# Macaron layer (FFN, linear attention, FFN): the first two tiles interleaved on TensorE, one load queue, seven buffers for x, transposes issued at another point

## The chip, the cores and the metric

One Trainium2 chip, all 8 cores. Each core computes two of the sixteen sequences by itself; nothing passes between cores. The metric is the device time in microseconds (us) of the slowest core; lower is better. TensorE (PE) multiplies matrices, VectorE (DVE) and ScalarE (ACT) do elementwise work, GpSimd (POOL) does small work and issues the casting loads, SyncE (SP) issues plain loads, stores and DMA transposes. "PEld" is TensorE's weight load.

## The reference, cut to what matters

```python
def _ffn(x, W_r, W_k, W_v, mu_r, mu_k):
    x_prev = concatenate([zeros, x[:, :-1, :]], axis=1)
    xr = mu_r * x + (1.0 - mu_r) * x_prev
    xk = mu_k * x + (1.0 - mu_k) * x_prev
    r = sigmoid(einsum('btc,dc->btd', xr, W_r))
    k = einsum('btc,dc->btd', xk, W_k)
    return r * einsum('btc,dc->btd', square(relu(k)), W_v)

# x: [16, 2048, 1024] f32
x = x + 0.5 * _ffn(_layernorm(x), W_r, W_k, W_v, mu_r, mu_k)
x = x + _attn(_layernorm(x), qkv_w, qkv_b, gate_w, gate_b, ln_g, ln_b)   # causal, elu+1, no softmax
x = x + 0.5 * _ffn(_layernorm(x), W_r, W_k, W_v, mu_r, mu_k)
```

## The kernel before

A core's 4096 rows are cut into 8 tiles of 512 rows (4 blocks of 128). The layer runs as 24 positions p: 0 to 7 the first FFN, 8 to 15 attention, 16 to 23 the second FFN, each over the same 8 tiles. Results go through DRAM (`y1s`, `y2s`), and each next stage reads them from there. Weights are f32 in DRAM (4.2 MB each) and cast to bf16 by the loads that POOL issues.

An FFN tile p on each engine:

- PE: K (64 matmuls, `pe_wx` L217, the first tile in `pe_first_k` L207), then R (64, `pe_xw` L225), then V (64, L225). Each of the 24 groups of 8 matmuls takes the next of 8 PSUM banks (`Banks.take`) and waits until the group 8 before it was read out.
- ACT: relu and square of K into `kaT` (L463, L466), which frees K's banks; tanh of R into `th` (L472), which frees R's banks; and for the tile after, the scaled shift `act_mix` (L448, 16 of them: 8 for K's input, 8 for R's). Where the next tile was prepared early, the first eight stand behind tanh 4 to 7, two after each; else all sixteen stand behind tanh 7.
- DVE: the mixing of the tile after (`v_mixing` L590, 16, each waiting for its `act_mix`, each `act_mix` for the mixing two before it); the gate (L633) that reads V's bank and frees it, 8 of them; the residual (L640), 4. It also prepares a coming tile: statistics (`v_stats` L543, a pair for each block, and L545), then the normalization (`v_normalize` L554) after POOL's rstd (L391, L394).
- SP: transposes of the normalized blocks `xn` into `xT` (L338, 4 per tile), loads of x for preparation into three buffers `xp` (L324), loads of x for the residual into three buffers `xr` (L330), stores (L379). All in one order written out in `sync_program`; an SP instruction that waits holds all behind it.

`prepared_at(m)` says at which position tile m is normalized: one ahead of it for tiles 1, 17 and the attention's, two ahead for the other FFN tiles. Transposes of tile n are issued in position n - 1 after `v_carry_in` (L580, L583: last column of the tile before is copied, which needs all 16 mixings of that tile), which opens `v_ffn`. Block 3 of a tile that is prepared two ahead is loaded behind these transposes; its statistics close `v_ffn`, and it is normalized in the next position.

At the start, POOL issues w_fk in 4 pieces, w_fr, w_fv; SP holds the loads of tile 1's x until w_fk has landed. In position n of 2 to 8 POOL's order has one or two half weights of the attention behind the rstd of tile n (`load_w_half`, L402).

`v_ffn` before, the part between preparation and gates:

```python
if mixes:
    banks.wait(v, ("K", p, 7))
    for i in range(8):
        v_mixing(v, n, i)
...
if mixes:
    banks.wait(v, ("R", p, 7))
for b in range(4):
    ...gate, mixing 8+g, gate, mixing, residual
```

Of the kernel before, what the change touches and what calls it, by code (L numbers as in the profile page):

```python
# [23 lines left out]
NXP = 3  # L24
# [65 lines left out]
def build_program():  # L90
# [52 lines left out]
    prod = RB[:, 30720:32768].bitcast(F32).rearrange("p (s t) -> p s t", s=2)  # L143
    xkT = RC[:, 0:4096].rearrange("p (c t) -> p c t", c=8)
# [11 lines left out]
    d_w = {n: S("d_" + n) for n in ("w_fr", "w_fv", "w_g", "w_k", "w_q", "w_v")}  # L156
    d_w0 = [S(f"d_w_fk{i}") for i in range(4)]
    d_w2 = {n: S("d2_" + n) for n in ("w_fk", "w_fr", "w_fv")}
    d_xp = [S(f"d_xp{i}") for i in range(NXP)]
    d_xr = [S(f"d_xr{i}") for i in range(NXR)]  # L160
    d_st = [S(f"d_st{i}") for i in range(NXR)]
    d_xT, v_xa, act_xa = S("d_xT"), S("v_xa"), S("act_xa")
# [7 lines left out]

    def x_block(n, b):

        if n == 0 and b < NXR:
            return xr[b], d_xr[b], 16
        q = 4 * n + b - NXR
        return xp[q % NXP], d_xp[q % NXP], 16 * (q // NXP + 1)
# [23 lines left out]
    def pe_first_k(t):  # L200
        ps = [banks.take(t, ("K", 0, jc)) for jc in range(8)]
        for cc in range(8):
            t.wait_ge(v_mix, cc + 1)
            if cc % 2 == 0:
                t.wait_ge(d_w0[cc // 2], 16)
            for jc in range(8):
                op = t.matmul(out=ps[jc][:], lhsT=wf1["k"][:, cc, jc * 128:(jc + 1) * 128],  # L207
                              rhs=xkT[:, cc, :], start=(cc == 0), stop=(cc == 7))
                if cc == 7:
                    banks.done(op, ("K", 0, jc))  # L210

# [17 lines left out]
    def pe_ffn(t, p):  # L229
        f = ffn_no(p)  # L230
        w, dw = (wf1, d_w) if p < NT else (wf2, d_w2)
        if p == 0:
            pe_first_k(t)
        else:
            if p == NT * 2:
                t.wait_ge(d_w2["w_fk"], 16)
            t.wait_ge(v_mix, 16 * f + 8)
            for jc in range(8):
                pe_wx(t, ("K", p, jc), w["k"], jc, xkT)
        if f % NT == 0:  # L240
            t.wait_ge(dw["w_fr"], 16)
        t.wait_ge(v_mix, 16 * f + 16)
        for g in range(8):
            pe_xw(t, ("R", p, g), w["r"], g, xrT)
        if f % NT == 0:
            t.wait_ge(dw["w_fv"], 16)
        t.wait_ge(act_ka, 8 * f + 8)
        for g in range(8):
            pe_xw(t, ("V", p, g), w["v"], g, kaT)
# [58 lines left out]
    def tensor_program(t):  # L308
        t.wait_ge(d_idb, 16)
        pe_first_transposes(t)  # L310
        for p in range(NPOS):
            if is_attn(p):
                pe_attn(t, p)
            else:
                pe_ffn(t, p)


    def load_xp(sy, q):
        n, b = divmod(q + NXR, 4)
        if n >= NPOS:  # L320
            return
        if q >= NXP:
            sy.wait_ge(v_norm, q + NXR - NXP + 1)
        sy.dma_start(out=xp[q % NXP][:], in_=source(n)[rows(n, b), :]).then_inc(d_xp[q % NXP], 16)  # L324
# [15 lines left out]

    def sync_program(sy):
# [5 lines left out]
        load_xp(sy, 0)  # L347
        sy.dma_start(out=cmask[:], in_=CM).then_inc(d_cm, 16)
        sy.wait_ge(d_w0[3], 16)
        for q in range(1, 1 + NXP):  # L350
            load_xp(sy, q)
        for p in range(NPOS):
            n, m = p + 1, p + 2
            if is_attn(p):
                for b in range(3):
                    load_xr(sy, 4 * p + b)
            if n < NPOS and prepared_at(n) == p:
                for b in range(4):
                    load_xp(sy, 4 * n + b)
            if is_attn(p):  # L360
                banks.wait(sy, ("V", p, 7))
            if n < NPOS:
                for b in range(4):
                    transpose_block(sy, n, b)
                if prepared_at(n) < p:
                    load_xp(sy, 4 * n + 3)
            if p and not is_attn(p):
                for b in range(3):
                    load_xr(sy, 4 * p + b)
            if m < NPOS and prepared_at(m) == p:  # L370
                for b in range(3):
                    load_xp(sy, 4 * m + b)
            for b in range(4):
                q = 4 * p + b
                if is_attn(p):
                    banks.evacuated(sy, ("AV", p, 2 * b + 1))
                else:
                    sy.wait_ge(vy.sem, 4 * ffn_no(p) + b + 1)
                sy.dma_start(out=target(p)[rows(p, b), :], in_=xr[q % NXR][:]).then_inc(d_st[q % NXR], 16)  # L379
                if b == 1:  # L380
                    load_xr(sy, 4 * p + 3)
        for s in range(NXR):
            sy.wait_ge(d_st[s], 16 * len(range(s, 4 * NPOS, NXR)))
# [15 lines left out]

    def load_w_half(g, name, h):  # L400
        w = W[name].rearrange("p (c d) -> p c d", c=8)
        g.dma_start(out=wa[name[2:]][:, 4 * h:4 * h + 4, :],  # L402
                    in_=w[:, 4 * h:4 * h + 4, :]).then_inc(d_w[name], 16)

    def gpsimd_program(g):
# [4 lines left out]
        for i in range(4):  # L410
            g.dma_start(out=wf1["k"][:, 2 * i:2 * i + 2, :],
                        in_=W["w_fk"].rearrange("p (c d) -> p c d", c=8)[:, 2 * i:2 * i + 2, :]
                        ).then_inc(d_w0[i], 16)
        pool_rstd(g, 0, 1, 4)
        load_w(g, "w_fr", wf1["r"], d_w["w_fr"])
        load_w(g, "w_fv", wf1["v"], d_w["w_fv"])
        g.dma_start(out=brep[:], in_=BVR).then_inc(d_brep, 16)
        for n in range(1, NPOS):
            pool_rstd(g, n)
            for i in {2: (0,), 3: (1,), 4: (2,), 5: (3, 4), 6: (5,), 7: (6,), 8: (7,)}.get(n, ()):  # L420
                load_w_half(g, ("w_g", "w_k", "w_q", "w_v")[i // 2], i % 2)
            if n == 2 * NT:
# [35 lines left out]
    def act_ffn(s, p):  # L458
        f, n = ffn_no(p), p + 1
        mixes = n < NPOS and not is_attn(n)  # L460
        for jc in range(8):
# [4 lines left out]
            s.activation(out=kaT[:, jc, :], in_=rl32[:, jc % 2, :], func=AF.Square,  # L466
                         scale=0.5).then_inc(act_ka, 1)
        for g in range(8):
            if f % NT:
                banks.evacuated(s, ("V", p - 1, g))  # L470
            ps = banks.wait(s, ("R", p, g))
            op = s.activation(out=th[:, g, :], in_=ps[:], func=AF.Tanh, scale=0.5)  # L472
            banks.release(op, ("R", p, g))
            if mixes and prepared_at(n) < p and g >= 4:
                act_mix(s, n, 2 * (g - 4))
                act_mix(s, n, 2 * (g - 4) + 1)
        if mixes:
            for i in range(8 if prepared_at(n) < p else 0, 16):
                act_mix(s, n, i)
        elif n < NPOS:  # L480
            act_affine(s, n)
# [42 lines left out]
    def scalar_program(s):  # L524
# [7 lines left out]
        for p in range(NPOS):  # L532
            if is_attn(p):
                act_attn(s, p)
            else:
                act_ffn(s, p)
# [48 lines left out]
    def v_mixing(v, n, i):  # L585
# [5 lines left out]
                               in1=u32[:, m % 2, :], op0=ALU.mult, op1=ALU.add).then_inc(v_mix, 1)  # L591

# [6 lines left out]

    def v_ffn(v, p):  # L600
# [3 lines left out]
        if mixes:  # L604
            v_carry_in(v, n)
# [3 lines left out]
        if later:  # L609
            v_stats(v, m, 0)  # L610
        if n < NPOS and prepared_at(n) < p:
            v_normalize(v, n, 3)
        if later:
            v_stats(v, m, 1)
            v_stats(v, m, 2)
        if later:
            for b in range(3):
                v_normalize(v, m, b)
        if mixes:
# [3 lines left out]
        elif n < NPOS:  # L623
            v_affine(v, n)
        if mixes:
            banks.wait(v, ("R", p, 7))
        for b in range(4):
            q = 4 * p + b
            for h in range(2):
                g = 2 * b + h  # L630
                banks.evacuated(v, ("R", p, g))
                ps = banks.wait(v, ("V", p, g))
                op = v.scalar_tensor_tensor(out=prod[:, h, :], in0=th[:, g, :], scalar=1.0, in1=ps[:],  # L633
                                            op0=ALU.add, op1=ALU.mult)
                banks.release(op, ("V", p, g))
                if mixes:
                    v_mixing(v, n, 8 + g)
            banks.evacuated(v, ("V", p, 2 * b + 1))
            v.wait_ge(d_xr[q % NXR], 16 * (q // NXR + 1))
            op = v.tensor_tensor(out=xr[q % NXR][:], in0=prod.rearrange("p s t -> p (s t)"),  # L640
                                 in1=xr[q % NXR][:], op=ALU.add)
            vy.done(v, op)
        if later:
            v_stats(v, m, 3)
# [179 lines left out]
```

## Time and profile before

| what | value |
|---|---|
| median of 3 runs (range) | 1435.96 us (1435.14 to 1436.81) |
| time of the profiled execution | 1436.85 us |
| its span on the slowest core | 1435.2 us (the 8 cores: 1427.0 to 1435.2) |
| PE busy | 1365.9 us, 95% |
| DVE, ACT, POOL busy | 841.8, 603.1, 119.2 us |
| HBM | 141.65 MB read, 50.33 MB written |

Times are from the start of the span. The time lies 1.65 us above the span: what lies around it. "Busy" of PE says little about lost time; the spacing of the groups of matmuls in PE's timeline says more.

### The profile page before, as it was taken

How to read it: one execution, taken by the hardware profiler on the slowest of the kernel's cores; microseconds unless marked ns; L12 is line 12 of the kernel's file. 1: busy time of each engine (PE TensorE's matmuls, PEld its weight loads, DVE VectorE, ACT ScalarE, POOL GpSimd, SP SyncE). 2: the span in 40 equal slices, each digit the busy share in tenths (PEclk: the TensorE clock that was granted, in tenths of full speed). 3: DMA queues.
4: the chain of work that ended last, by engine and by line, in shares of the span. 5: the costliest groups of instructions: out<-in, count | busy, mean ns of one | idle time of the engine just before them, and what ended most of it. 6: DMA issues, size and time to landing. Idle time of an engine off the chain costs nothing.

```text
span 1435.2 us, 20747 instructions; the slowest of 8 cores (1427.0 to 1435.2 us)
## 1 busy us (share of the span) xinstructions
PE 1365.9 (95%) x6608; PEld 623.5 (43%) x6608; DVE 841.8 (59%) x1406; ACT 603.1 (42%) x980; POOL 119.2 (8%) x215
## 2 busy tenths in 40 slices
PE   4859999899999999999999999999999999999998
PEld 2323443344344444444444444444444444444443
DVE  6385567555667664725516674653725777766652
ACT  3353556354623332323213241322433556655662
POOL 2100101011001010100100110010101011111000
PEclk9979999999999999999999999999999999999999
DMA  9856765777651434131311424233196665666431
GB/s 166 184 153 177 209 168 169 196 202 192 169 183 59 147 84 123 60 87 61 89 60 59 142 80 103 89 89 117 46 160 164 203 188 180 191 206 166 155 121 74
DMA packets 141322, 196.22 MB, mean 137 GB/s; under 512 B 102432, under 2 KB 102432, under 8 KB 139552
## 3 DMA queue, kind: packets, MB, share of 16 engines
q1 hardware_dynamic: 138624, 173.66, 40.0%
q0 software_dynamic: 2592, 21.23, 8.8%
q8 instruction: 55, 0.90, 0.3%
q14 instruction: 51, 0.42, 0.1%
HBM read 141.65 MB, written 50.33 MB: 134 GB/s over the span
## 4 chain that ended last, share of the span: by engine, by line
PE 72%; DVE 7%; DMA 7%; SPq 6%; issue 4%; ACT 2%; POOL 1%; DVEq 0%; ACTq 0%; POOLq 0%
PE ps L217 31%; PE ps L225 25%; PE ps L277 8%; PE ps L293 8%; SPq L338 6%; DMA xp<-x 4%; DVE xr L640 2%; DVE RC L590 2%; DVE bst L543 1%; DVE RB L633 1%; ACT RC L448 1%; DMA RB<-w_fk 1%; DMA xT<-xn 1%; DMA xr<-x 1%; POOL rstd L394 0%
## 5 line engine op out<-in xcount | busy, mean ns | idle before, releaser
L217 PE MATMUL ps<-xT,RA 128*128 128x512 bf16 x1536 | 333.1, 379 | 2.1 <-DVE xT L597 1.3
L448 ACT ACTIVATE RC<-xT,cder 128x512 f32<-128x512 bf16 x256 | 177.3, 719 | 221.1 <-DVE RC L590 154.3
L217 PEld LDWEIGHTS ps<-xT,RA 128*128 128x128 bf16 x1536 | 149.9, 98 | 184.1 <-issue 3.8
L590 DVE SCALAR_TENSOR_TENSOR RC<-xT,cols_s,RC 128x512 bf16<-128x512 bf16 x256 | 185.6, 748 | 49.1 <-ACT RC L448 49.1
L543 DVE BATCH_NORM_STATS2 bst<-xp 128x6 f32<-128x512 f32 x186 | 119.2, 683 | 155.1 <-DMA xp<-x 98.1
L493 ACT ACTIVATE RC<-ps,cder 128x512 f32<-128x512 f32 x64 | 43.9, 687 | 219.7 <-PE ps L217 219.7
L391 POOL TENSOR_SCALAR vare<-mv 128x1 f32<-128x1 f32 x96 | 36.8, 383 | 1193.8 <-DVE mv L545 1193.6
L225 PE MATMUL ps<-RB 128*128 128x512 bf16 x512 | 117.5, 390 | 14.0 <-ACT RC L472 13.4
L217 PE MATMUL ps<-RC,RB 128*128 128x512 bf16 x448 | 102.7, 386 | 24.8 <-DVE RB L633 24.8
L293 PE MATMUL ps<-RB,RC 128*128 128x512 bf16 x544 | 120.0, 379 | 0.0
L277 PE MATMUL ps<-RC,RB 128*128 128x512 bf16 (+3 forms) x640 | 119.0, 348 | 0.0
L225 PE MATMUL ps<-RB,RC 128*128 128x512 bf16 x512 | 111.8, 379 | 3.1 <-DMA RB<-w_fr 3.1
L633 DVE SCALAR_TENSOR_TENSOR RB<-RC,ps 128x512 f32<-128x512 f32 x128 | 87.6, 684 | 42.2 <-PE ps L225 29.9
L217 PE MATMUL ps<-RC,RA 128*128 128x512 bf16 x512 | 111.8, 379 | 0.0
L225 PE MATMUL ps<-RA,RC 128*128 128x512 bf16 x512 | 111.8, 379 | 0.0
L225 PE MATMUL ps<-RA,RB 128*128 128x512 bf16 x512 | 111.8, 379 | 0.0
L225 PE MATMUL ps<-RA,xT 128*128 128x512 bf16 x512 | 111.8, 379 | 0.0
L472 ACT ACTIVATE RC<-ps 128x512 f32<-128x512 f32 x128 | 74.2, 592 | 70.0 <-PE ps L225 70.0
L513 ACT CAST RC<-ps 128x512 bf16<-128x512 f32 x48 | 27.9, 583 | 152.8 <-PE ps L277 152.8
L463 ACT ACTIVATE RB<-ps 128x512 f32<-128x512 f32 x128 | 75.0, 586 | 32.1 <-PE ps L217 28.4
L466 ACT ACTIVATE RB<-RB 128x512 bf16<-128x512 f32 x128 | 80.6, 630 | 11.7
L277 PEld LDWEIGHTS ps<-RC,RB 128*128 128x128 bf16 x640 | 60.0, 98 | 58.3
(62 smaller groups left out, 1170.9 us busy)
## 6 DMA issues: line engine op xcount, KB each, us to landing
xr<-x SPq DMA_DIRECT2D x32, 512.0 KB, 5.7
y1s<-xr SPq DMA_DIRECT2D x32, 512.0 KB, 2.8
xp<-y1s SPq DMA_DIRECT2D x32, 512.0 KB, 3.5
xr<-y1s SPq DMA_DIRECT2D x32, 512.0 KB, 4.9
y2s<-xr SPq DMA_DIRECT2D x32, 512.0 KB, 3.3
xp<-y2s SPq DMA_DIRECT2D x32, 512.0 KB, 4.6
xr<-y2s SPq DMA_DIRECT2D x32, 512.0 KB, 5.5
y<-xr SPq DMA_DIRECT2D x32, 512.0 KB, 2.9
```

The lines of the kernel that those rows point to most:

```text
L217: op = t.matmul(out=ps[:], lhsT=w[:, cc, jc * 128:(jc + 1) * 128], rhs=act[:, cc, :], start=(cc == 0), stop=(cc == 7))
L225: op = t.matmul(out=ps[:], lhsT=act[:, cc, b * 128:(b + 1) * 128], rhs=w[:, cc, h * 512:(h + 1) * 512], start=(cc == 0), stop=(cc == 7))
L277: op = t.matmul(out=ps[:, lo:TT], lhsT=KT[:, cc, j * 128:(j + 1) * 128], rhs=qT[:, cc, lo:TT], start=(cc == 0), stop=(cc == 7))
L293: op = t.matmul(out=ps[h][:], lhsT=aT[:, j, b * 128:(b + 1) * 128], rhs=Vb[:, j, h * 512:(h + 1) * 512], start=(j == 4 * ti), stop=(j == l ...
L338: sy.dma_start(out=xT[:, :, X0 + b * 128:X0 + (b + 1) * 128], in_=xn[:, b, :], transpose=True).then_inc(d_xT, 16)
L448: s.activation(out=u32[:, m % 2, :], in_=xT[:, cc, X0 - 1:X0 - 1 + TT], func=AF.Identity, scale=om[:, cc:cc + 1]).then_inc(act_u, 1)
L463: op = s.activation(out=rl32[:, jc % 2, :], in_=ps[:], func=AF.Relu)
L466: s.activation(out=kaT[:, jc, :], in_=rl32[:, jc % 2, :], func=AF.Square, scale=0.5).then_inc(act_ka, 1)
L472: op = s.activation(out=th[:, g, :], in_=ps[:], func=AF.Tanh, scale=0.5)
L543: op = v.bn_stats(out=bst[:, b, h, :], in_=x[:, h * 512:(h + 1) * 512])
L590: v.scalar_tensor_tensor(out=dst[:, cc, :], in0=xT[:, cc, X0:X0 + TT], scalar=mu[:, cc:cc + 1], in1=u32[:, m % 2, :], op0=ALU.mult, op1=AL ...
L633: op = v.scalar_tensor_tensor(out=prod[:, h, :], in0=th[:, g, :], scalar=1.0, in1=ps[:], op0=ALU.add, op1=ALU.mult)
```

## The change

Tile 0 and 1 run on PE as K0, R0, K1, V0, R1, V1. R0 goes through the weight in the order in which its four pieces arrive. Relu of K0 goes to `th` first, all eight, then the squares. Tile 1's squares go to a buffer of their own, `ka1`.

One load queue: POOL issues w_fk in 4 pieces, x of tile 1 (4 blocks), w_fr in 4 pieces, w_fv.

Seven buffers for x in the FFNs (four more, in memory that the stage leaves free): SP issues x of tile p + 3 in position p, behind the loads for the residual. In the FFNs `v_carry_in` of the tile after next stands right behind mixing 15, the tile p + 2 is prepared whole at the start of `v_ffn` (in positions 0 and 16, where both p + 1 and p + 2 have to be prepared, p + 2 comes after the mixings and ahead of the gates), and its transposes are issued at the end of position p, between store 2 and store 3. `act_mix` 0 to 7 stand behind tanh 2 to 5. The half weights go one to a position, the last two later. The last block's residual and store go in two halves.

The core of the diff ("..." marks what is left out):

```diff
+    xs1 = [RA[:, 24576 + 2048 * i:26624 + 2048 * i].bitcast(F32) for i in range(4)]
+    xs2 = [RB[:, 2048 * i:2048 * (i + 1)].bitcast(F32) for i in range(4)]
...
+            elif n <= NT:
+                home = (xs_s[0:4] + xp_s)[(4 * (n - 1) + b) % 7]
+            elif n <= 2 * NT:
+                home = xp_s[(4 * (n - 1) + b) % NXP]
+            else:
+                home = (xs_s[4:8] + xp_s)[(4 * (n - 2 * NT - 1) + b) % 7]
...
     def tensor_program(t):
         pe_first_transposes(t)
-        for p in range(NPOS):
+        pe_first_k(t)
+        pe_first_r(t)
+        pe_k(t, 1)
+        pe_v(t, 0)
+        pe_r(t, 1)
+        pe_v(t, 1)
+        for p in range(2, NPOS):
...
+    def load_x(sy, n, b):
+        x, loaded, _, prior = x_home[n, b]
+        if prior:
+            sy.wait_ge(v_norm, 4 * prior[0] + prior[1] + 1)
+        elif n == 2 * NT + 1 and b == 0:
+            banks.wait(sy, ("QK", 2 * NT - 1, 4 * NTS - 5))
...
+    def sync_ffn(sy, p):
+        m = p + 2
+        if p:
+            for b in range(3):
+                load_xr(sy, 4 * p + b)
+        if p in (0, 2 * NT):
+            if p:
+                for b in range(3):
+                    load_x(sy, m, b)
+            for b in range(4):
+                transpose_block(sy, p + 1, b)
+            for b in range(3 if p else 0, 4):
+                load_x(sy, m, b)
+        if p + 3 < NPOS and prepared_at(p + 3) == p + 1:
+            for b in range(4):
+                load_x(sy, p + 3, b)
+        if p == 0:
+            for b in range(4):
+                transpose_block(sy, m, b)
+        store(sy, p, 0)
+        store(sy, p, 1)
+        load_xr(sy, 4 * p + 3)
+        store(sy, p, 2)
+        if p and transposes:
+            for b in range(4):
+                transpose_block(sy, m, b)
+        if p < NPOS - 1:
+            store(sy, p, 3)
+        else:
+            last_store(sy)
...
     def gpsimd_program(g):
+        load_w_pieces(g, "w_fk", wf1["k"])
         pool_rstd(g, 0, 1, 4)
-        load_w(g, "w_fr", wf1["r"], d_w["w_fr"])
+        for b in range(4):
+            g.dma_start(out=x_block(1, b)[0], in_=X[rows(1, b), :]).then_inc(d_x1[b], 16)
+        load_w_pieces(g, "w_fr", wf1["r"])
         load_w(g, "w_fv", wf1["v"], d_w["w_fv"])
...
+    def act_first_two(s):
+        act_first_ka(s)
+        for i in range(8):
+            act_mix(s, 1, i)
+        for g in range(8):
+            act_tanh(s, 0, g)
+        for i in range(8, 16):
+            act_mix(s, 1, i)
+        act_ka_of(s, 1)
...
     def v_mixing(v, n, i):
+        if i == 15 and n + 1 < NPOS and not is_attn(n + 1):
+            v_carry_in(v, n + 1)
...
     def v_ffn(v, p):
         if n < NPOS and prepared_at(n) == p:
             for step in range(4):
                 v_prep(v, n, step)
             banks.wait(v, ("K", p, 7))
             for i in range(8):
                 v_mixing(v, n, i)
+            if p == 0:
+                banks.wait(v, ("R", p, 7))
+                for i in range(8, 16):
+                    v_mixing(v, n, i)
+            for step in range(4):
+                v_prep(v, m, step)
+        else:
+            if later:
+                for b in range(4):
+                    v_stats(v, m, b)
+                for b in range(4):
+                    v_normalize(v, m, b)
```

## Rows read from the trace of the kernel before

**Rows 1.** What PE waited for: engine, line, releaser: us in total, times, longest.

```profile
PE ps L217 <- DVE RB L633: 24.8, 19, 16.1
PE ps L225 <- ACT RC L472: 13.4, 7, 4.4
```

**Rows 2.** PE's timeline, first FFN: start, length, what, [idle before <-releaser].

```profile
22.62 16.13 PE L207 MATMUL ps<-RC,RB 128*128 128x512 bf16 x64 [3.17 <-DVE RC L590]
41.84 13.97 PE L225 MATMUL ps<-RB,RC 128*128 128x512 bf16 x64 [3.09 <-DMA RB<-w_fr]
56.42 13.97 PE L225 MATMUL ps<-RB 128*128 128x512 bf16 x64 [0.61 <-DMA RB<-w_fv]
86.45 16.64 PE L217 MATMUL ps<-RC,RB 128*128 128x512 bf16 x64 [16.05 <-DVE RB L633]
...
136.71 13.98 PE L217 MATMUL ps<-RC,RB 128*128 128x512 bf16 x64
...
409.97 41.60 PE L217 MATMUL ps<-xT,RA 128*128 128x512 bf16 x192
```

**Rows 3.** The same timeline, second FFN.

```profile
1097.18 13.98 PE L217 MATMUL ps<-RC,RA 128*128 128x512 bf16 x64
...
1138.62 13.98 PE L217 MATMUL ps<-RC,RA 128*128 128x512 bf16 x64
...
1414.89 13.98 PE L225 MATMUL ps<-RA,RB 128*128 128x512 bf16 x64
```

**Rows 4.** A table of stretches: us, busy by engine, granted clock, DMA share, GB/s.

```profile
78.00:90.00 12.00, 3.55 (x9) 1.32 (x10) 10.99 (x16) 7.40 (x11) 0.00 (x0) 0.50 0.37 131
```

**Rows 5.** The timeline of SP's queue: issuing time of loads and transposes.

```profile
27.77 39.56 SPq L324 DMA_DIRECT2D xp<-x  x7
...
103.33 12.98 SPq L338 DMA_TRANSPOSE xT<-xn  x4
...
243.12 17.49 SPq L338 DMA_TRANSPOSE xT<-xn  x4
...
1190.16 5.39 SPq L338 DMA_TRANSPOSE xT<-xn  x4
```

**Rows 6.** Timeline: ACT's first mix behind the transposes of tiles 2 and 5.

```profile
118.65 1.34 ACT L448 ACTIVATE RC<-xT,cder 128x512 f32<-128x512 bf16 x2 [6.24 <-DMA xT<-xn]
...
244.51 0.82 POOL L402 DMA_DIRECT2D RA<-w_q  x1
264.38 1.33 ACT L448 ACTIVATE RC<-xT,cder 128x512 f32<-128x512 bf16 x2 [13.22 <-DMA xT<-xn]
```

**Rows 7.** The transposes of one undisturbed tile (tile xT, 1187 to 1200 us).

```profile
DMA to landing us min/median/max: 3.1/3.3/3.3
```

**Rows 8.** Timeline of DVE at the start.

```profile
34.83 0.18 DVE L583 COPY xT<-xT 128x8 bf16<-128x8 bf16 x1
...
46.35 1.29 DVE L543 BATCH_NORM_STATS2 bst<-xp 128x6 f32<-128x512 f32 x2 [11.33 <-DMA xp<-x]
...
56.84 1.29 DVE L543 BATCH_NORM_STATS2 bst<-xp 128x6 f32<-128x512 f32 x2 [8.90 <-DMA xp<-x]
```

**Rows 9.** Timeline of DVE: statistics, normalization, and one that waits for POOL.

```profile
59.13 1.28 DVE L543 BATCH_NORM_STATS2 bst<-xp 128x6 f32<-128x512 f32 x2
...
60.64 0.79 DVE L554 TENSOR_SCALAR xn<-xp,mv,rstd 128x1024 bf16<-128x1024 f32 x1
...
66.12 0.81 DVE L554 TENSOR_SCALAR xn<-xp,mv,rstd 128x1024 bf16<-128x1024 f32 x1 [0.85 <-POOL rstd L394]
```

**Rows 10.** Timeline of ACT and DVE in position 16: first mix, first and last gate.

```profile
1125.56 1.32 ACT L448 ACTIVATE RC<-xT,cder 128x512 f32<-128x512 bf16 x2
...
1132.72 0.68 DVE L633 SCALAR_TENSOR_TENSOR RB<-RC,ps 128x512 f32<-128x512 f32 x1
...
1145.97 0.68 DVE L633 SCALAR_TENSOR_TENSOR RB<-RC,ps 128x512 f32<-128x512 f32 x1
```

**Rows 11.** Timeline of DVE, the end: the last residual.

```profile
1429.83 1.23 DVE L640 TENSOR_TENSOR xr<-RB,xr 128x1024 f32<-128x1024 f32 x1 [0.17 <-DVE RB L633]
```

More of the change, by code:

```diff
@@ L155, in build_program @@
     d_cols, d_idb, d_cm, d_brep = S("d_cols"), S("d_idb"), S("d_cm"), S("d_brep")
-    d_w = {n: S("d_" + n) for n in ("w_fr", "w_fv", "w_g", "w_k", "w_q", "w_v")}
-    d_w0 = [S(f"d_w_fk{i}") for i in range(4)]
+    d_w = {n: S("d_" + n) for n in ("w_fv", "w_g", "w_k", "w_q", "w_v")}
+    d_w0 = {n: [S(f"d_{n}{i}") for i in range(4)] for n in ("w_fk", "w_fr")}
     d_w2 = {n: S("d2_" + n) for n in ("w_fk", "w_fr", "w_fv")}
     d_xp = [S(f"d_xp{i}") for i in range(NXP)]
+    d_xs = [S(f"d_xs{i}") for i in range(8)]
+    d_x1 = [S(f"d_x1_{i}") for i in range(4)]
     d_xr = [S(f"d_xr{i}") for i in range(NXR)]
     d_st = [S(f"d_st{i}") for i in range(NXR)]
+    d_last = S("d_last")
     d_xT, v_xa, act_xa = S("d_xT"), S("v_xa"), S("act_xa")
@@ L210, in pe_first_k, with pe_first_r @@
                     banks.done(op, ("K", 0, jc))
+    def pe_first_r(t):
+        ps = {}
+        for cc in range(8):
+            t.wait_ge(v_mix, 8 + cc + 1)
+            if cc % 2 == 0:
+                t.wait_ge(d_w0["w_fr"][cc // 2], 16)
+            for g in range(8):
+                b, h = divmod(g, 2)
+                if cc == 0:
+                    ps[g] = banks.take(t, ("R", 0, g))
+                op = t.matmul(out=ps[g][:], lhsT=xrT[:, cc, b * 128:(b + 1) * 128],
+                              rhs=wf1["r"][:, cc, h * 512:(h + 1) * 512], start=(cc == 0), stop=(cc == 7))
+                if cc == 7:
+                    banks.done(op, ("R", 0, g))
     def pe_wx(t, key, w, jc, act, act_half=0):
@@ L339, in transpose_block, with store, last_store, sync_attn @@
                      transpose=True).then_inc(d_xT, 16)
+    def store(sy, p, b):
+        q = 4 * p + b
+        if is_attn(p):
+            banks.evacuated(sy, ("AV", p, 2 * b + 1))
+        else:
+            sy.wait_ge(vy.sem, 4 * ffn_no(p) + b + 1)
+        sy.dma_start(out=target(p)[rows(p, b), :], in_=xr[q % NXR][:]).then_inc(d_st[q % NXR], 16)
+    def last_store(sy):
+        p, b = NPOS - 1, 3
+        x = xr[(4 * p + b) % NXR]
+        for h in range(2):
+            sy.wait_ge(vy.sem, 4 * ffn_no(p) + b + 1 + h)
+            sy.dma_start(out=target(p)[rows(p, b), h * 512:(h + 1) * 512],
+                         in_=x[:, h * 512:(h + 1) * 512]).then_inc(d_last, 16)
+    def sync_ffn(sy, p):
[14 more added lines that the diff above has]
+                load_x(sy, p + 3, b)
+        transposes = m < NPOS and prepared_at(m) == p
+        if p == 0:
[12 more added lines that the diff above has]
+            last_store(sy)
+    def sync_attn(sy, p):
+        n = p + 1
+        for b in range(3):
+            load_xr(sy, 4 * p + b)
+        for b in range(4):
+            load_x(sy, n, b)
+        banks.wait(sy, ("V", p, 7))
+        for b in range(4):
+            transpose_block(sy, n, b)
+        if not is_attn(n):
+            for b in range(4):
+                load_x(sy, n + 1, b)
+        store(sy, p, 0)
+        store(sy, p, 1)
+        load_xr(sy, 4 * p + 3)
+        store(sy, p, 2)
+        store(sy, p, 3)
     def sync_program(sy):
@@ L346, in sync_program @@
         load_xr(sy, 2)
-        load_xp(sy, 0)
+        load_x(sy, 0, 3)
         sy.dma_start(out=cmask[:], in_=CM).then_inc(d_cm, 16)
-        sy.wait_ge(d_w0[3], 16)
-        for q in range(1, 1 + NXP):
-            load_xp(sy, q)
         for p in range(NPOS):
-            n, m = p + 1, p + 2
             if is_attn(p):
[L355 to L381, printed above, removed]
+                sync_attn(sy, p)
+            else:
+                sync_ffn(sy, p)
         for s in range(NXR):
-            sy.wait_ge(d_st[s], 16 * len(range(s, 4 * NPOS, NXR)))
+            sy.wait_ge(d_st[s], 16 * len(range(s, 4 * NPOS - 1, NXR)))
+        sy.wait_ge(d_last, 32)
     def pool_rstd(g, n, first=0, end=4):
@@ L419, in gpsimd_program @@
             pool_rstd(g, n)
-            for i in {2: (0,), 3: (1,), 4: (2,), 5: (3, 4), 6: (5,), 7: (6,), 8: (7,)}.get(n, ()):
+            if 2 <= n <= NT:
+                i = n - 2
+                if i == 4:
+                    banks.wait(g, ("V", 1, 7))
+                if i == 6:
+                    g.wait_ge(v_norm, 4 * NT + 4)
                 load_w_half(g, ("w_g", "w_k", "w_q", "w_v")[i // 2], i % 2)
+            if n == NT:
+                banks.wait(g, ("K", NT - 1, 7))
+                load_w_half(g, "w_v", 1)
             if n == 2 * NT:
@@ L456, in act_affine, with act_first_ka, act_ka_of @@
                          bias=bcol[:, cc:cc + 1]).then_inc(act_xa, 1)
-    def act_ffn(s, p):
-        f, n = ffn_no(p), p + 1
-        mixes = n < NPOS and not is_attn(n)
+    def act_first_ka(s):
+        for jc in range(8):
+            ps = banks.wait(s, ("K", 0, jc))
+            op = s.activation(out=th[:, jc, :], in_=ps[:], func=AF.Relu)
+            banks.release(op, ("K", 0, jc))
+        for jc in range(8):
+            banks.evacuated(s, ("K", 0, jc))
+            s.activation(out=kaT[:, jc, :], in_=th[:, jc, :], func=AF.Square,
+                         scale=0.5).then_inc(act_ka, 1)
+    def act_ka_of(s, p):
         for jc in range(8):
@@ L531, in scalar_program @@
             act_mix(s, 0, i)
-        for p in range(NPOS):
+        act_first_two(s)
+        for p in range(1, NPOS):
             if is_attn(p):
@@ L608, in v_ffn @@
                 v_prep(v, n, step)
[L609 to L619, printed above, removed]
             banks.wait(v, ("K", p, 7))
@@ L622, in v_ffn @@
                 v_mixing(v, n, i)
-        elif n < NPOS:
-            v_affine(v, n)
-        if mixes:
+            if p == 0:
[4 more added lines that the diff above has]
+                v_prep(v, m, step)
+        else:
+            if later:
+                for b in range(4):
+                    v_stats(v, m, b)
+                for b in range(4):
+                    v_normalize(v, m, b)
+            if mixes:
+                banks.wait(v, ("K", p, 7))
+                for i in range(8):
+                    v_mixing(v, n, i)
+            elif n < NPOS:
+                v_affine(v, n)
+        if mixes and p:
             banks.wait(v, ("R", p, 7))
         for b in range(4):
-            q = 4 * p + b
             for h in range(2):
                 g = 2 * b + h
[L631 to L636, printed above, removed]
-                    v_mixing(v, n, 8 + g)
[L638 to L644, printed above, removed]
+                v_gate(v, p, g)
+                if mixes and p:
+                    v_mixing(v, n, 8 + g)
+                if p == NPOS - 1 and b == 3:
+                    v_last_residual(v, h)
+            if p < NPOS - 1 or b < 3:
+                v_residual(v, p, b)
     def v_den(v, p):
```

130 lines of the change are left out of this document (82 added, 48 removed).

## The prediction

> **What bounds the kernel now.** PE is busy for 95% of the span, so I read what it waited for first, then its timeline, and only then the engines behind the waits. The list of waits [rows 1] has two large entries: K groups that wait for DVE's gates of the tile before (24.8 us in all, one of them 16.1) and V groups that wait for ACT's tanh (13.4 us). Both are waits for a PSUM bank. The timeline tells where. Groups of 64 matmuls that nothing holds follow each other at 13.81 us, so an FFN tile costs 41.44 us: in the second FFN position 17 starts 41.44 us after position 16 and the last V group lies just where seven tiles put it, so no time is lost there [rows 3]. The first FFN loses in two places [rows 2]. K0 starts at 22.62 and K2 at 136.71, which is 114.1 us for two tiles, 31.2 over their price: K0 runs in part at a low rate (16.13), R0 and V0 wait for their weights, K1 waits 16.05 and then takes 16.64 instead of 13.81; the granted clock was 0.50 in the stretch from 78 to 90 us [rows 4], which is the lower level, 1.2 GHz, behind a pause of 16 us. From K2 to the attention's first group at 409.97 it is 273.3 us for six tiles, 24.6 over 6 x 41.44.
>
> The cause in tiles 2 to 7 shows in SP's queue: the four transposes of a tile take 12.98 or 17.49 us to issue there, against 5.39 in the second FFN [rows 5]. The long ones are those that meet half weights on POOL's queue. ACT's first mix stands at 118.65 and 264.38 [rows 6], 15.3 and 21.3 us behind the first transpose (one half weight in flight, then two); undisturbed it is 5.39 and 3.3 for the last one's landing [rows 5, 7], some 8. A late mix makes the gates late, and these free the next K's banks.
>
> **The change, part by part.**
>
> *First two tiles.* Nothing up to K0 moves, and K0 ends at 38.8. In the one queue x of tile 1 comes behind w_fk, which had landed at 27.8 (SP's next load waited for it [rows 5]). w_fr landed 14.1 us later and w_fv 14.6 after that [rows 2]. Four blocks of x are 2.1 MB, half a weight's 4.2, so 7 us: x1 at 34.8, w_fr at 49, w_fv at 63 to 65. R0 eats w_fr by pieces; the last quarter of its matmuls (3.5 us) starts at 49 at the earliest, and its eight banks at once have to be freed by eight relus, up to 2 us. R0 ends near 54.3, against 55.8 before.
>
> DVE is free for tile 1 at 35.0 (the carry copy [rows 8]). One block's statistics take 1.51 and a normalization 0.72, the last one 0.85 more for POOL [rows 9]: first block normalized at 38.8, last at 44.9. Now the term that decides. The transposes start at 39, with w_fr and w_fv in flight on POOL's queue up to about 65. Nearest rows: 21.3 us with two half weights in flight for 16 of them, 15.3 with one, 8 with none. Here the weights are there all the time, so I take 23, a little over the longest row: landed at 62. Eight mixings take 7.2 (the first mix to the first gate [rows 10]), tanh of R0 stands behind them and frees the banks: K1 at 69.3, after a pause of 15 us. K1 then costs 16.5 as before, V0, R1 and V1 13.8 each, as their inputs are there: w_fv at 65, x2 after it (POOL's queue is then empty), so DVE prepares tile 2 from about 80 to 90, the gates of V0 run behind V0's groups, and R1's banks are free by the time it needs them. What is queued behind `v_prep` on DVE is these gates and the stores, and they hold nothing before 127. K2 at 69.3 + 16.5 + 41.4 = 127.2, against 136.7: **-9.5 us**. Bounds: with undisturbed transposes landed at 50 K1 starts at 57.2 and K2 at 113 (-23); with the transposes held until w_fv is in, K2 at 132 (-5).
>
> *Tiles 2 to 7.* The statistics now open the position, x being there a tile ahead, and only then comes POOL's half weight: four times 1.51 and the rstd are some 7 to 8 us behind the carry, while the transposes start at the carry, by then issued (5.39). The steady state, from K(p) on: carry about 3, transposes landed at 11 to 12, normalization of p + 2 until 15, mixes behind tanh 2 at 13.8 + 5.2 = 19, eight of them by 27; the first gate is wanted at 29.3. Even transposes that take 21 us would end at 24, the mixings at 31, and that is inside the 4.1 us that the gates may be late: in position 16 the last gate ends at 1146.65 and the eighth K group wants the bank at 1138.62 + 12.09 = 1150.7 [rows 3, 10]. So all the excess goes: **-24.6 us**. Bound: half of it stays if one wait of each pair does (-12). The half weights of w_v now wait for x of tile 8 and for K7; V of the attention wants them 41 us later, and a half takes some 7 (half of 14.1): nothing.
>
> *Attention.* Same code and order; 687.2 us from 409.97 to 1097.18 stay. x of tile 17 now goes into SP's queue behind the last QK group, ahead of the stores of tile 15. A block on that queue took 18.6 us beside a weight (27.77 to 46.35 [rows 5, 8]). What could be late is the residual block 3 of tile 15, whose banks K16 wants only with its seventh group, 10 us in. I take 0; up to +5.
>
> *Position 16.* Here the change costs time. ACT has no mix of tile 17 ahead of tanh 7, so the mixings start at 1125.6 as before and the first gate could follow at 1132.7 [rows 10]. But now the whole preparation of tile 18 stands between them on DVE: 4 x 1.51, 2 x 0.72, 0.85 and twice 0.8, that is 9.9 us [rows 9]. Behind it wait the eight gates, the mixings 8 to 15 and the residuals, and for the gates K17's banks. The last gate shifts from 1146.65 to 1156.5, 5.8 us over what K17's eighth group can bear, and the wait adds 0.2: **+6.0 us**. The first group waits 4.7; the low clock after that is hidden, since the gates set the pace. Bounds: 0 if ACT and DVE got their work done earlier for a reason that I don't see, +8 with a slow clock on top. Positions 18 to 23 gain nothing, since they lose nothing now.
>
> *The end.* The last residual (1.23 [rows 11]) is halved and so is the last store: 0.6 off DVE and about 0.4 off the store, **-1.0** (-0.5 to -1.8).
>
> Sum: -9.5 - 24.6 + 6.0 - 1.0 = -29.1. The profiled execution took 1436.85, so 1407.8; it lies 0.9 above the median of the runs, so **1407**.
>
> **The rivals.**
>
> 1. The transposes of tile 1 are hardly disturbed. For it: w_fr now comes in pieces and x lies in the same queue. Against: both long rows have just this pairing. K2 at 113 to 118 instead of 127: 1395.
>
> 2. The transposes wait for the weights outright. In the trace SP's queue got two blocks of x (1.05 MB, as much as four transposes) through between 27.77 and 56.84, while weights were in flight [rows 5, 8]: 29 us. From 39 that is 68, or some 2 us after w_fv at 65. K1 at 74, K2 at 132: 1412. The Trainium skill, "DMA: Bandwidth & Descriptors", section "Queues, rings and completion order", says that each DMA engine goes round the rings and drains one packet of one before it turns to the next; by that rule a queue of small pieces gets little beside a queue of large ones, and the time would be this rival's 1412. The trace agrees as to the direction: a block took 18.6 us beside a weight.
>
> 3. Tiles 2 to 7 keep part of their loss. The first two tiles leave DVE late (the gates of V1 end some 10 us into K2), and half weights still meet some transposes. Half of 24.6 stays: 1419.
>
> 4. K17 loses nothing, because the mixings of tile 17 come earlier than the trace lets me see: 1401.
>
> 5. Slower: x three tiles ahead, four blocks of 0.5 MB in each position, collides with the transposes of every FFN tile. It decides once the gates come more than the 4.1 us late that the banks bear. If each of positions 17 to 23 then loses 4.1, as tiles 2 to 7 do now (24.6 / 6), that is +28.7, and the first FFN keeps its 24.6: 1437 - 9.5 + 28.7 + 6 - 1 = 1461. Against it: the second FFN makes the same transfers per tile today and its transposes take 5.39.
>
> That the change doesn't do what it says would look like rival 3 in full: the loads are ahead but nobody starts sooner; 1431.
>
> **How the numbers follow.** Forecast 0.46 (1407, its own range 1402 to 1411), rival 1 0.22, rival 2 0.11, rival 3 0.11, rival 4 0.04, rival 5 0.03, nothing moved 0.03. The range takes in rivals 1, 2 and 3, with 1391 for an early K2 and an end at its better bound, and 1420 for rival 3. A measurement of this kernel can tell some 0.2%, 3 us, from no change. Only rival 5 and part of the last case are above 1433: faster 0.95, same 0.02, slower 0.03.
>
> **What would show it.** K1 starts at 69 in PE's timeline (57: rival 1; 74: rival 2) and K2 at 127. From K2 on, K groups are 41.44 us apart up to the attention, and the attention's first group stands at 376. In SP's queue transposes take 5 to 6 us to issue in all FFN tiles from 3 on. In position 16 (its K at 1063), statistics and normalizations of tile 18 stand between the mixings and the first gate, K17 starts 46 us after K16 and lasts until 61 after it, where it would be 55.3 undisturbed. The prediction is wrong if K17 starts 41.4 us after K16, or if V groups still wait for tanh.

## The result, and the profile after

The changed kernel takes 1419.6 us (median of 4 runs) against 1436.4: ratio 0.9868 (95% interval 0.9827 to 0.9908). The forecast was 1407, its range 1391 to 1420, so the way is right and the gain came out smaller: 19.1 us between the two profiled executions (1436.85 and 1417.72), where the sum had 29.1. One of the four runs (1440.3) was in the slow state, in which the cores of one die ran at a lower clock (0.97 against 0.99); the ratio leaves it out, and the other three took 1412.3, 1417.7 and 1421.5 us.

PE's timeline on the slowest core, to be held against [rows 2, 3]:

```profile
span 1416.2 us, 20770 instructions; the slowest of 8 cores (1404.3 to 1416.2 us)
```

```profile
23.06 16.43 PE L228 MATMUL ps<-RC,RB 128*128 128x512 bf16 x64 [3.17 <-DVE RC L718]
39.33 15.38 PE L243 MATMUL ps<-RB,RC 128*128 128x512 bf16 x64
73.22 15.26 PE L253 MATMUL ps<-RC,RB 128*128 128x512 bf16 x64 [18.51 <-DVE RC L718]
88.31 13.98 PE L261 MATMUL ps<-RB 128*128 128x512 bf16 x64
102.12 13.98 PE L261 MATMUL ps<-RB,RC 128*128 128x512 bf16 x64
115.94 7.07 PE L261 MATMUL ps<-RB,RA 128*128 128x512 bf16 x32
129.28 9.33 PE L261 MATMUL ps<-RB,RA 128*128 128x512 bf16 x32 [6.27 <-ACT RC L580]
138.44 13.98 PE L253 MATMUL ps<-RC,RB 128*128 128x512 bf16 x64
...
387.08 41.60 PE L253 MATMUL ps<-xT,RA 128*128 128x512 bf16 x192
...
1072.53 13.98 PE L253 MATMUL ps<-RC,RA 128*128 128x512 bf16 x64
...
1118.77 16.41 PE L253 MATMUL ps<-RC,RA 128*128 128x512 bf16 x64 [4.63 <-DVE RB L733]
...
1162.65 13.98 PE L253 MATMUL ps<-RC,RA 128*128 128x512 bf16 x64
...
1397.47 13.98 PE L261 MATMUL ps<-RA,RB 128*128 128x512 bf16 x64
```

The starts give the account of the 19.1 us, stretch by stretch (the slowest core of each execution, which is core 4 before and core 3 after):

| stretch | before | after | difference | forecast |
|---|---|---|---|---|
| start to K0 | 22.62 | 23.06 | +0.4 | 0 |
| K0 to K2 | 114.09 | 115.38 | +1.3 | -9.5 |
| K2 to attention | 273.26 | 248.64 | -24.6 | -24.6 |
| attention | 687.21 | 685.45 | -1.8 | 0 |
| K16 to K18 | 82.88 | 90.12 | +7.2 | +6.0 |
| K18 to V23 | 234.83 | 234.82 | 0 | 0 |
| V23 to the end of the span | 20.31 | 18.73 | -1.6 | -1.0 |
| around the span | 1.65 | 1.52 | -0.1 | 0 |

One row holds nearly all of the miss. In the timeline of SP, POOL, ACT and DVE between K0 and K2 on that core:

```profile
39.32 24.03 SPq L383 DMA_TRANSPOSE xT<-xn  x4
...
65.71 1.33 ACT L545 ACTIVATE RC<-xT,cder 128x512 f32<-128x512 bf16 x2 [19.49 <-DMA xT<-xn]
...
87.80 12.99 SPq L383 DMA_TRANSPOSE xT<-xn  x4
...
92.37 1.09 POOL L492 DMA_DIRECT2D RA<-w_g  x1
...
100.89 3.83 SPq L392 DMA_DIRECT2D y1s<-xr  x2
...
111.19 0.33 SPq L375 DMA_DIRECT2D xr<-x  x1
...
115.86 1.23 DVE L741 TENSOR_TENSOR xr<-RB,xr 128x1024 f32<-128x1024 f32 x1 [12.55 <-DMA xr<-x]
...
127.26 1.39 ACT L545 ACTIVATE RC<-xT,cder 128x512 f32<-128x512 bf16 x2 [15.49 <-DVE RC L718]
```

Tile 1's transposes crawl beside the weights (24 us to issue, landed at 65.7). Then tile 2's transposes meet the first half weight (13 us to issue); store 0 stands behind them in SP's queue, the load of residual block 3 waits for that store, VectorE waits 12.55 us for the block, and behind this residual stand the statistics of tile 3, the mixings of tile 2, ACT's mixes and tanh of R1, for which V1 waits 6.27 us. The second half of V1 then takes 9.33 instead of 7. Seven cores escape most of it: there V1 waits 1.4 us at most, K2 starts at 126.8 to 130.6, on this one at 138.4, and the time is that of the slowest core. Their spans are 1404 to 1409 us.

The half weight goes out beside these transfers on all eight cores. On six the transposes take 6.8 to 8.7 us to issue, and the load of block 3 goes out 8.5 to 10.2 us after the first store; on core 4 they take 14.95, but the load goes out 3.3 us after the store. Only on core 3 are both long: 12.99 for the transposes, 10.3 from the store (100.89) to the load (111.19).

### The profile page after: what moved, and what is told of

Same layout as the page of the kernel before. It is cut to its first block, busy times and chain, and to the rows that moved or that the text cites. A ratio compares the mean times of both kernels' runs of the same rounds, so it can differ in the third digit from the quotient of the medians.

```text
span 1416.2 us, 20770 instructions; the slowest of 8 cores (1404.3 to 1416.2 us)
## 1 busy us (share of the span) xinstructions
PE 1361.7 (96%) x6608; PEld 625.2 (44%) x6608; DVE 843.1 (60%) x1407; ACT 604.0 (43%) x980; POOL 118.1 (8%) x222
## 4 chain that ended last, share of the span: by engine, by line
PE 88%; DVE 4%; SPq 3%; DMA 2%; ACT 2%; issue 1%; POOL 0%; DVEq 0%; ACTq 0%; POOLq 0%
PE ps L253 37%; PE ps L261 35%; PE ps L330 8%; PE ps L314 8%; SPq L383 2%; DVE bst L671 2%; DVE RC L718 1%; ACT RC L545 1%; DMA xr<-x 1%; DMA y1s<-xr 1%; PE ps L341 0%; DMA xT<-xn 0%; POOL rstd L478 0%; ACT RC L580 0%; DVE xn L682 0%
## 5 line engine op out<-in xcount | busy, mean ns | idle before, releaser
L475 POOL TENSOR_SCALAR vare<-mv 128x1 f32<-128x1 f32 x96 | 32.4, 337 | 1102.5 <-DVE mv L673 1102.4
L330 PE MATMUL ps<-RB,RC 128*128 128x512 bf16 x544 | 120.0, 379 | 0.0
L253 PE MATMUL ps<-RC,RB 128*128 128x512 bf16 x448 | 99.1, 383 | 18.5 <-DVE RC L718 18.5
L261 PE MATMUL ps<-RB 128*128 128x512 bf16 x448 | 97.8, 379 | 0.0
L261 PE MATMUL ps<-RB,RC 128*128 128x512 bf16 x448 | 97.8, 379 | 0.0
L568 ACT ACTIVATE RB<-ps 128x512 f32<-128x512 f32 x120 | 71.2, 593 | 59.6 <-PE ps L253 59.3
L873 DVE SCALAR_TENSOR_TENSOR xr<-ps,rden,xr 128x512 f32<-128x512 f32 x64 | 44.9, 748 | 73.7 <-PE ps L330 42.8
L741 DVE TENSOR_TENSOR xr<-RB,xr 128x1024 f32<-128x1024 f32 x63 | 77.0, 1222 | 19.3 <-DMA xr<-x 16.4
```

Source lines behind the costliest of these rows:

```text
L253: op = t.matmul(out=ps[:], lhsT=w[:, cc, jc * 128:(jc + 1) * 128], rhs=act[:, cc, :], start=(cc == 0), stop=(cc == 7))
L261: op = t.matmul(out=ps[:], lhsT=act[:, cc, b * 128:(b + 1) * 128], rhs=w[:, cc, h * 512:(h + 1) * 512], start=(cc == 0), stop=(cc == 7))
L330: op = t.matmul(out=ps[h][:], lhsT=aT[:, j, b * 128:(b + 1) * 128], rhs=Vb[:, j, h * 512:(h + 1) * 512], start=(j == 4 * ti), stop=(j == l ...
L568: op = s.activation(out=rl32[:, jc % 2, :], in_=ps[:], func=AF.Relu)
L873: op = v.scalar_tensor_tensor(out=y, in0=ps[:], scalar=rden[:, b:b + 1], in1=y, op0=ALU.mult, op1=ALU.add)
```

## The experiments

Each is the named kernel with the edit shown; "..." marks what is left out. Runs of the kernel before on the same chip are the base of each ratio. The lines shown are those of the slowest core, if no other is named.

**Position 16.**

```diff
             for step in range(4):
                 v_prep(v, n, step)
+            if p:
+                for step in range(4):
+                    v_prep(v, m, step)
             banks.wait(v, ("K", p, 7))
```

(and only position 0 keeps it behind the mixings)

> The changed kernel, with one edit: in position 16 the preparation of tile 18 stands ahead of tile 17's mixings on VectorE, where it waits for nothing but ScalarE, and no longer between mixings and gates. Theory (the preparation holds the gates, and these the banks of K17): the 4.63 us wait before K17 and its slow pace (16.41 for 64 matmuls) go, K17 starts 41.44 us after K16 and K18 82.9 after it instead of 90.1: 6.5 to 7.2 us off every core. Rival (x of tile 18 or the transposes of tile 17 come too late for the early preparation, so that it holds the mixings instead): K18 more than 86 us after K16, less than half of the gain.

Measured 1407.0 us (1404.5 to 1414.8), ratio 0.9811 (0.9777 to 0.9845). PE's timeline:

```profile
1069.16 13.98 PE L253 MATMUL ps<-RC,RA 128*128 128x512 bf16 x62
...
1110.60 13.98 PE L253 MATMUL ps<-RC,RA 128*128 128x512 bf16 x63
...
1152.04 13.98 PE L253 MATMUL ps<-RC,RA 128*128 128x512 bf16 x63
```

K17 and K18 are 41.44 us apart, 82.88 from K16 to K18 against 90.12: the wait is gone and the preparation of tile 18 finds room ahead of the mixings. The loss in position 16 is the place of these four steps. That is 7.2 us of the 10.7 between the slowest spans (1416.2 and 1405.5); the rest is a milder outlier, core 0 here, where V1 waits 3.36 us and K2 starts at 134.9.

**The first half weight.**

```diff
                 i = n - 2
+                if i == 0:
+                    g.wait_ge(d_xT, 64 * 2)
```

> The changed kernel, with one edit: POOL issues the first half weight (w_g) only once the four transposes of tile 2 have landed. Theory (on some cores a half weight in flight stretches these transposes, the first store and the load of residual block 3 behind them come late, and V1 then waits for tanh): transposes of tile 2 take 5 to 7 us to issue instead of 13, the 12.55 us wait of the residual for block 3 falls to under 6, V1 waits on no core, K2 starts at 127 to 129 on all of them; the slowest core is at 1406 to 1410, that is 4 to 10 us less. Rival (the store and load chain is late by itself, since the store waits behind four transposes in any case, or reads of other cores make it late): V1 still waits 2 us or more on the slowest core, time within 3 us of the changed kernel's.

Measured 1411.1 us (1410.5 to 1412.9), ratio 0.9832 (0.9817 to 0.9848). Tile 2's transposes and the wait for the block, in the timeline:

```profile
87.90 6.85 SPq L383 DMA_TRANSPOSE xT<-xn  x4
...
110.33 1.23 DVE L743 TENSOR_TENSOR xr<-RB,xr 128x1024 f32<-128x1024 f32 x1 [6.09 <-DMA xr<-x]
```

V1 waits 0.8 us on one core, 0.4 on another and not at all on six; K2 starts at 127.1 to 130.9 on all eight. The slowest span is 1408.9 instead of 1416.2: the outlier was this half weight. The waits carry this, and not the time by itself, as the interval of the ratio overlaps that of the changed kernel (0.9827 to 0.9908).

**w_fv behind tile 1's transposes.**

```diff
-        load_w(g, "w_fv", wf1["v"], d_w["w_fv"])
...
             pool_rstd(g, n)
+            if n == 1:
+                g.wait_ge(d_xT, 64)
+                load_w(g, "w_fv", wf1["v"], d_w["w_fv"])
```

> The changed kernel, with one edit: w_fv (and the bias rows behind it) is issued only once the four transposes of tile 1 have landed, so that after w_fr nothing of POOL's queue is in flight beside them. Theory (the transposes starve beside the weights; that is why they were landed at 65.7 and K1 began at 73.2): they land at 53 to 57, K1 starts at 60 to 64, w_fv lands about 14 us after its issue, near 70, in time for V0 at 76: K2 8 to 13 us earlier than in the changed kernel, 1395 to 1402 where no later wait eats it. Rival A (the transposes are slow by themselves at this point, not by the weight): K1 at 70 or later, nothing gained. Rival B (w_fv then comes too late for V0, or x of tile 2 does for the gates): K1 early but V0, R1 or V1 wait, K2 within 4 us of the changed kernel's.

Measured 1406.4 us (1404.6 to 1413.5), ratio 0.9814 (0.9781 to 0.9847), above the 1395 to 1402 of the theory. On the slowest core:

```profile
38.84 10.97 SPq L383 DMA_TRANSPOSE xT<-xn  x4
...
73.77 19.56 SPq L383 DMA_TRANSPOSE xT<-xn  x4
```

```profile
59.22 15.52 PE L253 MATMUL ps<-RC,RB 128*128 128x512 bf16 x63 [4.67 <-DVE RC L720]
...
116.95 8.76 PE L261 MATMUL ps<-RB,RA 128*128 128x512 bf16 x31 [7.68 <-ACT RC L582]
...
125.55 13.98 PE L253 MATMUL ps<-RC,RB 128*128 128x512 bf16 x63
```

K1 starts 14 us earlier, as the theory says. On seven cores K2 follows at 112.6 to 118.1 and their spans are 1390 to 1396; this one waits 7.7 us in V1. Its second transposes take 19.56 us to issue, and the chain of the changed kernel follows: VectorE waits 14.2 us for residual block 3. They do not lie beside w_fv, which was issued at 52.1 and took 20.6, so was in at 72.7; the first half weight, issued at 78.3, does lie beside them. The span of 1403.0 is the time.

**The kernel before, with the half weights late.**

```diff
             for i in {2: (0,), 3: (1,), 4: (2,), 5: (3, 4), 6: (5,), 7: (6,), 8: (7,)}.get(n, ()):
+                g.wait_ge(d_xT, 64 * n)
                 load_w_half(g, ("w_g", "w_k", "w_q", "w_v")[i // 2], i % 2)
```

> The kernel before, with one edit: each half weight of the attention is issued only once the transposes that it met have landed; three buffers, old order. Theory (what stretched tiles 2 to 7 of the first FFN is the half weight beside the transposes, not the buffers or the place of the transposes): the transposes take 5 to 7 us to issue in tiles 2 to 8, and 15 to 24 us of the 24.6 between K2 and the attention go: 1412 to 1421. Rival (the chain of the old order, block 3 loaded behind the transposes and normalized before the mixings, is too long for 41.44 us by itself): the issue times fall but 10 us or more of the 24.6 stay, 1422 to 1432.

Measured 1408.7 us, ratio 0.9811 (0.9794 to 0.9829), which is below the range that was expected.

```profile
103.76 5.36 SPq L338 DMA_TRANSPOSE xT<-xn  x4
```

```profile
131.17 13.98 PE L217 MATMUL ps<-RC,RB 128*128 128x512 bf16 x64
...
379.81 41.60 PE L217 MATMUL ps<-xT,RA 128*128 128x512 bf16 x192
```

From K2 to the attention it is 248.64 us, with three buffers and the old order: all of the 24.6 is gone. K2 starts at 126.7 to 131.2 on the eight cores, against 128.2 to 136.7 in the kernel before, since the first disturbance fell into tile 1's V group too. One line does in these six tiles what the whole change does, and without the loss in position 16. It also brings K2 to where the changed kernel has it on seven cores (126.8 to 130.6): as the changed kernel has them, the interleaved first tiles and the one queue gain next to nothing over this line. What they can give shows only with w_fv and the first half weight held back (K2 at 114.6 to 117.8, the last run but one).

**The changed kernel, with the half weights put back on the transposes.**

```diff
                 i = n - 2
+                if n < NT:
+                    g.wait_ge(v_carry, n + 1)
```

> The changed kernel, with one edit that puts the disturbance back: the half weights of tiles 3 to 7 are issued when the carry copy of the same tile is done, which is when SP issues that tile's transposes. Theory of the prediction (the new order has room: transposes that take 21 us still end in time for the gates): transposes take 11 to 13 us to issue again, and from K2 to the attention it is still 248.6 us. Rival (only the timing of the half weights was worth anything, buffers and order give no room): the six tiles take 255 us or more, with waits of K for gates or V for tanh as before the change.

One run: 1412.4 us. The transposes of tiles 3 to 7 take 11.1 to 11.7 us to issue, as most did in the kernel before, and no group of PE is held up by it:

```profile
182.61 11.51 SPq L383 DMA_TRANSPOSE xT<-xn  x4
```

```profile
133.07 13.98 PE L253 MATMUL ps<-RC,RB 128*128 128x512 bf16 x64
...
381.71 41.60 PE L253 MATMUL ps<-xT,RA 128*128 128x512 bf16 x192
```

Again 248.64. So the two cures are separate: without the disturbance the old order is fast enough, and with it the new order (more buffers, earlier statistics and transposes, mixes behind tanh 2) has room for 11 us of issuing. In the changed kernel either would have done. Which of its three parts gives the room was not tried.

**The three edits together.**

> The changed kernel with the edits of the three runs before it together: tile 18 prepared ahead of tile 17's mixings, the first half weight behind tile 2's transposes, w_fv behind tile 1's. Theory (three separate losses that add up): K1 at 59 to 60, V1 waits on no core, K2 at 112 to 118 on all cores, K17 41.4 us after K16; slowest core 1386 to 1391, time 1387 to 1393, against 1404 to 1421 for each edit alone and for the changed kernel. Rival (with w_fv late, w_fv itself lies beside tile 2's transposes, so that the store and load chain behind them still makes V1 wait): K2 at 120 or later on some core, 1394 to 1403.

Measured 1396.6 us, ratio 0.9694 (0.967 to 0.9718). The rival held in part: V1 waits 1.6 to 5.0 us on all eight cores, K2 is at 117.2 to 124.6. But the reason isn't w_fv, which was in at 75.4 on the slowest core, when the transposes began (75.3; 9.4 to 12.2 us to issue on the eight). The load of residual block 3 lies beside the half weight that has just been let go, and took 12.5 us on core 0:

```profile
89.70 0.61 POOL L492 DMA_DIRECT2D RA<-w_g  x1 [8.60 <-DMA xT<-xn]
...
90.98 0.33 SPq L375 DMA_DIRECT2D xr<-x  x1
...
102.77 1.23 DVE L745 TENSOR_TENSOR xr<-RB,xr 128x1024 f32<-128x1024 f32 x1 [10.78 <-DMA xr<-x]
```

**The half weight behind that load, too.**

```diff
                     g.wait_ge(d_xT, 64 * 2)
+                    g.wait_ge(d_xr[0], 32)
```

> The kernel of the three edits, with the first half weight held a little longer: until the residual block 3 of tile 0 is loaded, too. Theory (in the run before, that load lay beside the half weight and took 12.5 us, the residual waited 10.8 for it on VectorE, and the statistics of tile 3, the mixings of tile 2 and so tanh of R1 stood behind it): the load takes 5 to 7 us, V1 waits under 1 us on all cores, K2 at 113 to 118, slowest core 1385 to 1390, time 1387 to 1392. Rival (the residual is late because its store comes first and frees the buffer, whatever is in flight): V1 still waits 2 us or more on most cores, time within 2 us of 1396.6.

Measured 1390.0 us (1389.0 to 1391.1), ratio 0.9678 (0.9662 to 0.9694). V1 waits on no core, K2 is at 114.6 to 117.8, the spans lie within 1385.3 to 1388.5. The residual's wait on the slowest core is 2.1 us. The transposes of tile 2 are hardly quicker than in the run before (8.3 to 11.3 us), so it was the load that made V1 wait.

```profile
59.76 16.72 PE L253 MATMUL ps<-RC,RB 128*128 128x512 bf16 x64 [5.24 <-DVE RC L723]
...
117.76 12.47 PE L253 MATMUL ps<-RC,RB 128*128 128x512 bf16 x57
```

**Is the interleaving needed?** The kernel before with late half weights, and

```diff
-        sy.wait_ge(d_w0[3], 16)
-        for q in range(1, 1 + NXP):
-            load_xp(sy, q)
...
+        g.wait_ge(v_norm, 4)
+        for b in range(3):
+            g.dma_start(out=xp[(1 + b) % NXP][:], in_=X[rows(1, b), :]).then_inc(d_x1[b], 16)
         load_w(g, "w_fr", wf1["r"], d_w["w_fr"])
```

> The kernel before with the half weights late (as in the run of that) and one part of the change: three blocks of x of tile 1 go into POOL's queue between w_fk and w_fr. PE's order stays K0, R0, V0, K1, the rest is the old kernel's. It asks whether the interleaving of the first two tiles is worth anything beside the place of these loads. Theory A (the loads' place is what counts; V0 between R0 and K1 fills the time in which the transposes of tile 1 crawl beside the weights): R0 starts at 49 to 51 when w_fr is there, V0 ends near 78, the transposes have landed at 63 to 66, K1 starts at 77 to 80 with less than 2 us of waiting, K2 at 118 to 122; time 1397 to 1402. Theory B (the interleaving is needed): K1 starts at 84 or later as before, K2 at 126 to 131, time 1406 to 1411, no better than the half weights alone.

Measured 1403.5 us, ratio 0.973 (0.967 to 0.979). K2 is at 123.6 to 127.0, between the two theories. The reason shows in SP's queue and in PE's timeline:

```profile
39.77 23.09 SPq L329 DMA_DIRECT2D xp<-x  x4
63.03 7.46 SPq L343 DMA_TRANSPOSE xT<-xn  x4
```

```profile
81.94 16.61 PE L222 MATMUL ps<-RC,RB 128*128 128x512 bf16 x64 [6.97 <-DVE RB L639]
```

With three buffers block 3 of tile 1 can only be loaded on SP's queue beside the weights, and the transposes stand behind the loads there. The place of x in the queue brings 3 to 5 us even so (K2 and the time against the run with late half weights, which was on another chip). Whether it would bring the rest with a fourth buffer and without the interleaving wasn't tried; the interleaving by itself was not run alone.

## Why the prediction was right or wrong

*Tiles 2 to 7, -24.6:* right to 0.1, and the transposes take 5.3 to 6.5 us to issue in the tiles from 3 on. But those 5.3 to 6.5 us show that in the changed kernel the transposes of these tiles no longer met a half weight, so its 24.6 needs no slack. The slack argument (transposes of 21 us would still do) holds for 11 to 12 us, as the colliding run shows; more wasn't tried. What I did not see: I had named the half weight as the cause and then credited three parts of the change with the cure at once. The late half weights alone bring it.

*First two tiles, -9.5 against +1.3 on the slowest core:* this is the step that failed. "I take 23 ... landed at 62": it was 65.7, and K1 started at 73.2 instead of 69.3. That this is the weights' doing is shown by the run with w_fv late: 11 us to issue, K1 at 59. The larger part is the sentence that what stands behind the preparation of tile 2 on VectorE "holds nothing before 127". I followed DVE's queue and not SP's: store 0 behind four transposes, residual block 3 behind store 0, DVE behind that. V1 lost 8.7 us with the slow clock (138.44 - 115.94 - 13.81; the granted clock was 0.51 from 129.3 to 134.0). So K1's later start costs 3.5, V1 8.7, and K1 itself took 1.4 less than the 16.5 of the sum: 10.8 together, which is the miss. The half weight that meets these transposes stood in rival 3 as a remark, without a price.

On seven cores K2 came at 126.8 to 130.6, close to the 127.2 of the sum. But the 136.7 that I took it from was the worst core of the kernel before, where K2 starts at 128.2 to 136.7. Core by core K2 came 0.9 to 6.2 us earlier on seven (4.0 in the middle) and 10.3 later on the eighth, so -9.5 was met on no core: I held a typical core after against the worst of eight before.

*Position 16, +6.0:* the hold by the preparation is right, size 7.2 on this core (6.4 to 7.4 on the eight). K17's wait of 4.63 is the 4.7 of the sum; K17 then took 2.4 more than its 13.81 (16.41, less the overlap of its end), where the sum had 1.3. Wrong is "the low clock after that is hidden, since the gates set the pace": PE waits for no gate after the first, the granted clock was 0.50 from 1118.7 to 1123.0 and 0.91 in the 4 us behind, and that set the pace.

*Attention:* -1.8 and not 0; of the waits at the start of its second tile (1.31 and 0.40 us before, at 476 and 477) 0.24 is left. Why is open.

*The end:* -1.6, within its bounds.

*Rivals:* rival 1 is refuted (K1 at 57). Rival 2 (K1 at 74, the transposes held until w_fv is in) is the nearest by K1's start, 73.2; w_fv was in at 60.0, not 65, and the transposes landed 5.7 us later, so whether they crawl at a steady pace or nearly stand until the weights are in stays open. Its price of 1412 leaves out V1's wait. On the eight cores K1 starts at 69.3 to 73.2, so the forecast's 69.3 was the best of them. 3, 4 and 5 did not occur. The Trainium skill, "DMA: Bandwidth & Descriptors", section "Queues, rings and completion order", says that each DMA engine goes round the rings and drains a whole packet of one before it turns to the next. The trace agrees as to the direction: as the trace counts packets, the transposes went in packets of 256 bytes and the weights in packets of 4096 to 16384, and tile 1's transposes took 24.0 us to issue beside the weights and 11.0 with w_fv late. That the size of the packets is the reason is not shown by any run.

*The range:* 1419.6 lies inside it by 0.4 us, and by luck. The upper end of 1420 stood for rival 3, which did not occur; what brought the time there was the chain behind tile 2's transposes on one core, and the three runs of the ratio spread over 9 us, each with another slowest core, where I had said that 3 us could be told apart.

## What to carry to other kernels

Before adding buffers to hide a slow transfer, look at what lies beside it in the other queue, and try to move that: here one wait on POOL in the kernel before was worth 27 us, more than the 17 to 19 of the whole rewrite. When an instruction is moved past others in an in-order queue, follow each thing that the queue holds after it (a store, and the load that waits for the store's buffer) to the engine that needs it. And with several cores, price the worst core and the typical one apart, each against its like before: V1 waited on four cores not at all, on three for 0.2 to 1.4 us and on one for 6.3, and that one was the time of the kernel.

## What the runs showed of the hardware

Where transfers of SP's queue and weights of POOL's queue were in flight together, those of SP's queue slowed down more. Four transposes took 5.3 us to issue alone. In the colliding run they took 11.1 to 11.7 beside a half weight, while the half weights landed in 9.6 to 10.1 us, where the quickest of the changed kernel took 8.7. Beside w_fr and w_fv tile 1's took 21.7 to 24.7 us on the eight cores of the changed kernel; of this some 6.9 is the pace of the normalizations that they wait for, as tile 2's took with the first half weight late. A plain 0.5 MB load took 12.5 us beside a half weight.

The weights feel plain loads, though. The half weights of the changed kernel that met loads and stores of SP's queue took 12.0 to 16.8 us to land. With w_fv late, w_fv took 20.6 beside seven blocks of x, and w_fk of the second FFN, of the same size, 12.8 with nothing issued beside it.

```profile
22.48 0.61 POOL L482 DMA_DIRECT2D RB<-w_fv  x1
...
RB<-w_fv POOLq DMA_DIRECT2D x1, 2048.0 KB, 37.5
```

That is POOL's timeline and the list of DMA issues of the changed kernel: w_fv is in at 60.0. Before it was issued at 18.4 and its V0 could start at 56.42 [rows 2]; now it has 2.1 MB of x more ahead of it in the queue and four transposes beside it, and comes some 4 us later, less than the 7 that I gave to x alone. But before, SP got two of those blocks, half of the bytes, through beside the weights in that time [rows 5, 8], so half of the 7, 3.5 us by this estimate, is what the move should cost.
